# Routed attention with sums inverted through block transposes and a reordered group loop

## What was changed

- The sums are no longer inverted as 2 reciprocals of 128x128 from SBUF. VectorE transposes them from PSUM in 32x32 blocks into `sumt`, takes the reciprocal of every 32nd column (8 columns, since the ones matmul gave 32 equal rows), and transposes those back, spread 32 times, into `yz`.
- Even groups are still multiplied by GpSimd, odd groups now by VectorE. The semaphore `y_done` becomes `y_even` and `y_odd`; `sums_ready`, `sums_turned` and `sums_inverted` are new.
- TensorE turns the maxima of the next group behind the second half of the turned scores (and of the scores two groups ahead), no longer between the two halves, and into bank 2.
- ScalarE copies only the values out (256 columns), after two of the four exponentials of the next group.
- GpSimd adds the halves of a group before it splits the maxima of the group two ahead; before it was the other way round.
- Semaphores spent by an earlier layer are cleared by GpSimd in the layer before, to make room.

```diff
@@ -1515,7 +1517,7 @@
 
     def m_ps(g):
 
-        return ps[:, 7 if g == 0 else 0, 0:N // 2].bitcast(BF16)
+        return ps[:, 7 if g == 0 else 2, 0:N // 2].bitcast(BF16)
 
     def turned_bank(g, j):
...
@@ -1533,7 +1535,8 @@
     PE_TURNS = 4
     NAMES = ("loaded", "up_loaded", "matrices", "mats_ready", "mats_masked", "u_ready", "u_copied", "vt_ready",
              "vt_copied", "s_ready", "max_done", "parts", "m_ready", "m_copied", "st_ready", "exp_done", "pv_ready",
-             "y_kept", "halves_added", "inv_done", "y_done", "z1_ready", "relu_a", "relu_v", "z2_ready",
+             "y_kept", "halves_added", "sums_ready", "sums_turned", "sums_inverted", "inv_done", "y_even", "y_odd",
+             "z1_ready", "relu_a", "relu_v", "z2_ready",
              "z2_copied", "first_up", "first_relu", "first_ready", "first_read", "through")
     finished = sem("rb_finished")
     stored = sem("rb_stored")
...
@@ -1664,6 +1667,8 @@
 
                 def maxima(g):
                     pe.wait_ge(sg["parts"], 4 * (g + 1))
+                    if 1 <= g < G - 1:
+                        pe.wait_ge(sg["max_done"], scored(g + 1, 0))
                     for s in range(S):
                         mm = pe.transpose(m_ps(g)[:, s * 128:(s + 1) * 128],
                                           m.parts[:, g % 2, s, :, :].rearrange("p j r -> p (j r)"), m.identb[:, :])
...
@@ -1679,8 +1684,6 @@
                     ahead = g + 2 < G
                     if ahead:
                         pe.wait_ge(sg["max_done"], scored(g + 1, i))
-                        if i == 1:
-                            pe.wait_ge(sg["m_copied"], g + 2)
                     for t in range(S):
                         if ahead:
                             for j in pair(i):
...
@@ -1693,14 +1696,16 @@
                 def values(g):
                     pe.wait_ge(sg["exp_done"], J * (g + 1))
                     if g >= 1:
-                        pe.wait_ge(sg["y_kept"], g)
+                        pe.wait_ge(sg["sums_turned"], g)
                     for t in range(S):
                         for j in range(J):
                             at = (2 * g + t) * 128 + 32 * j
-                            pe.matmul(ps[rows_of(j), 6, 0:N], vtok[:, at:at + 32],
-                                      m.et[:, g % 2, j, t * N:(t + 1) * N], start=(t == 0), stop=(t == S - 1))
+                            mm = pe.matmul(ps[rows_of(j), 6, 0:N], vtok[:, at:at + 32],
+                                           m.et[:, g % 2, j, t * N:(t + 1) * N], start=(t == 0), stop=(t == S - 1))
+                    mm.then_inc(sg["pv_ready"], 1)
 
                 def sums(g):
+                    pe.wait_ge(sg["y_kept"], g + 1)
                     if g < G - 1:
                         pe.wait_ge(sg["halves_added"], g + 1)
                         for j in range(J):
...
@@ -1711,7 +1716,7 @@
                             for j in range(J):
                                 mm = pe.matmul(ps[rows_of(j), 6, N:2 * N], m.ones32[:, :],
                                                m.et[:, g % 2, j, t * N:(t + 1) * N], start=(t == 0), stop=(t == S - 1))
-                    mm.then_inc(sg["pv_ready"], 1)
+                    mm.then_inc(sg["sums_ready"], 1)
 
                 def project(k, bank):
...
@@ -1760,12 +1765,12 @@
                             pe.wait_ge(sg["vt_copied"], NCH)
                         if g >= 1:
                             values(g - 1)
-                        if g + 1 < G:
-                            maxima(g + 1)
                         pair_turned(g, 1)
                         if g == 0:
                             pe.wait_ge(sg["vt_copied"], 3)
                             token_values(3, 6)
+                        if g + 1 < G:
+                            maxima(g + 1)
                         if g >= 1:
                             sums(g - 1)
                     values(G - 1)
...
@@ -1787,7 +1792,8 @@
 
                     def chunk_up(k):
 
-                        pe.wait_ge(sg["y_done"], 2 * (k + 1))
+                        pe.wait_ge(sg["y_even"], k + 1)
+                        pe.wait_ge(sg["y_odd"], k + 1)
                         up(2 * k)
                         up(2 * k + 1)
...
@@ -1887,19 +1897,20 @@
 
                     def keep(g):
                         act.wait_ge(sg["pv_ready"], g + 1)
-                        act.activation(m.yz[:, g, :], ps[:, 6, :], ACT.Copy).then_inc(sg["y_kept"], 1)
+                        act.activation(m.yz[:, g, 0:N], ps[:, 6, 0:N], ACT.Copy).then_inc(sg["y_kept"], 1)
 
                     for g in range(G):
                         for j in range(J):
                             act.wait_ge(sg["st_ready"], J * g + j + 1)
                             if g >= 2 and j == 0:
                                 act.wait_ge(sg["pv_ready"], g - 1)
+                                act.wait_ge(sg["halves_added"], g - 1)
                             act.activation(m.et[:, g % 2, j, :], ps[:, turned_bank(g, j), :], ACT.Exp)\
                                 .then_inc(sg["exp_done"], 1)
                             if g == 0 and j % 2:
                                 copy_values(2 + j // 2, 6)
-                        if g >= 1:
-                            keep(g - 1)
+                            if g >= 1 and j == 1:
+                                keep(g - 1)
                     keep(G - 1)
 
                 def down(k):
...
@@ -1975,27 +1986,28 @@
 
                 def normalise(g):
 
-                    pool.wait_ge(sg["inv_done"], 2 * (g + 1))
+                    pool.wait_ge(sg["inv_done"], g + 1)
                     pool.tensor_tensor(h[:, g * N:(g + 1) * N], m.yz[:, g, 0:N], m.yz[:, g, N:2 * N],
-                                       ALU.mult).then_inc(sg["y_done"], 1)
+                                       ALU.mult).then_inc(sg["y_even"], 1)
 
                 def add_halves(g):
 
                     pool.wait_ge(sg["exp_done"], J * (g + 1))
                     if g >= 2:
-                        pool.wait_ge(sg["pv_ready"], g - 1)
+                        pool.wait_ge(sg["sums_ready"], g - 1)
                     pool.tensor_tensor(m.esum[:, g % 2, :, :], m.et[:, g % 2, :, 0:N], m.et[:, g % 2, :, N:2 * N],
                                        ALU.add).then_inc(sg["halves_added"], 1)
 
                 def attention():
-                    for g in range(G + 1):
-                        if g < G:
-                            split(g)
-                        if g >= 2:
-                            add_halves(g - 2)
-                        if g >= 4:
-                            normalise(g - 4)
-                    for g in range(G - 3, G):
+                    split(0)
+                    split(1)
+                    for g in range(G - 1):
+                        add_halves(g)
+                        if g + 2 < G:
+                            split(g + 2)
+                        if g >= 2 and g % 2 == 0:
+                            normalise(g - 2)
+                    for g in range(G - 2 - G % 2, G, 2):
                         normalise(g)
 
                 pool.wait_ge(old["through"], 3)
...
@@ -2078,10 +2090,23 @@
                         dve.wait_ge(sg["m_ready"], g + 1)
                         dve.tensor_copy(m.mrow[:, g % 2, :], m_ps(g)).then_inc(sg["m_copied"], 1)
 
-                    def invert(g, half):
-                        at = N + half * N // 2
-                        dve.wait_ge(sg["y_kept"], g + 1)
-                        dve.reciprocal(m.yz[:, g, at:at + N // 2], m.yz[:, g, at:at + N // 2]).then_inc(sg["inv_done"], 1)
+                    def invert(g):
+
+                        dve.wait_ge(sg["sums_ready"], g + 1)
+                        dve.transpose(m.sumt[:, :], ps[:, 6, N:2 * N]).then_inc(sg["sums_turned"], 1)
+                        dve.wait_ge(sg["sums_turned"], g + 1)
+                        dve.reciprocal(m.sinv[:, :], m.sumt[:, 0:N:32]).then_inc(sg["sums_inverted"], 1)
+
+                    def spread_inverses(g):
+
+                        dve.wait_ge(sg["sums_inverted"], g + 1)
+                        dve.transpose(m.yz[:, g, N:2 * N].rearrange("p (b c) -> p b c", c=32),
+                                      m.sinv[:, :].unsqueeze(2).broadcast_to([128, N // 32, 32])).then_inc(sg["inv_done"], 1)
+                        if g % 2:
+                            dve.wait_ge(sg["inv_done"], g + 1)
+                            dve.wait_ge(sg["y_kept"], g + 1)
+                            dve.tensor_tensor(h[:, g * N:(g + 1) * N], m.yz[:, g, 0:N], m.yz[:, g, N:2 * N],
+                                              ALU.mult).then_inc(sg["y_odd"], 1)
 
                     for g in range(2):
                         for i in range(2):
...
@@ -2089,17 +2114,17 @@
                     for g in range(G):
                         if g + 2 < G:
                             maximum(g + 2, 0)
+                        if g >= 2:
```

(37 more changed lines are left out.)

## The program it belongs to

```python
def step(h, p):
    op = jnp.argmax(h[0, 0, :NOPS])
    q = h @ p['wq'][op]
    k = h @ p['wk'][op]
    v = h @ p['wv'][op]
    attn = jax.nn.softmax(jnp.einsum('bqd,bkd->bqk', q, k) * scale, axis=-1)
    y = jnp.einsum('bqk,bkd->bqd', attn, v) @ p['wo'][op]
    h = jnp.where(p['am'][op], y, h)
    z = jax.nn.relu(h @ p['w1'][op] + p['b1'][op]) @ p['w2'][op] + p['b2'][op]
    h = jnp.where(p['fm'][op], z, h)
    return (h, None)
```

## Where the time went without the edit

| | before |
| --- | --- |
| device time, median of 3 (lowest to highest) | 639.78 us (639.44 to 642.41) |
| span of the profiled execution | 636.8 us |
| TensorE matmul busy | 548.4 us (86%) |
| VectorE busy | 424.8 us (67%) |
| ScalarE busy | 304.2 us (48%) |
| GpSimd busy | 166.9 us (26%) |
| row maxima (L2074), x48 | 57.7 us |
| reciprocals (L2084), x48 | 43.8 us |

### One profiled run, no edit

One profiled execution on the slowest core, in us unless ns is written; L12 is line 12 of the kernel. 1 busy time (PEld: TensorE's weight loads), 2 busy tenths in 40 slices (PEclk: granted clock), 3 DMA queues, 4 the chain that ended last, 5 costly groups with the idle time before them and its releaser, 6 DMA issues. The chain is left out here.

```text
span 636.8 us, 15030 instructions
## 1 busy us (share of the span) xinstructions
PE 548.4 (86%) x6156; PEld 329.8 (52%) x6156; DVE 424.8 (67%) x729; ACT 304.2 (48%) x511; POOL 166.9 (26%) x239
## 2 busy tenths in 40 slices
PE   7866889999999888787888789689988998899883
PEld 3556744559998632264555544326542654265420
DVE  5668977763224689686888768545866586658663
ACT  4156543333221200258888764244555455645573
POOL 1125520000000000404565500002670277037700
PEclk9577899999788889897999999679999999999998
DMA  7400033000000290000000000000000000000002
GB/s 236 44 3 3 4 117 102 1 2 1 1 1 0 50 206 11 1 2 2 2 2 2 3 18 1 9 11 1 2 2 11 1 2 1 11 1 2 1 6 69
DMA packets 21793, 15.04 MB, mean 24 GB/s; under 512 B 17209, under 2 KB 20313, under 8 KB 21082
## 3 DMA queue, kind: packets, MB, share of 16 engines
q1 hardware_dynamic: 21722, 14.00, 9.1%
HBM read 8.71 MB, written 1.08 MB: 15 GB/s over the span
## 5 line engine op out<-in xcount | busy, mean ns | idle before, releaser
L2074 DVE TENSOR_REDUCE R<-ps 128x4 f32<-128x1024 f32 x48 | 57.7, 1212 | 29.7 <-PE ps L1640 29.7
L1897 ACT ACTIVATE R<-ps 128x512 f32<-128x512 f32 x96 | 52.1, 594 | 50.4 <-PE ps L1654 50.4
L1434 POOL TENSOR_TENSOR R<-R 128x512 f32<-128x512 f32 x32 | 45.4, 1418 | 47.7 <-DVE R L1370 47.7
L1654 PE MATMUL ps<-tmpA,R 32*128 32x256 f32 x384 | 54.0, 387 | 0.0
L2084 DVE RECIPROCAL R<-R 128x128 f32<-128x128 f32 x48 | 43.8, 933 | 13.3 <-ACT R L1890 13.3
L1640 PE MATMUL ps<-R,tmpA 32*128 32x256 f32 x384 | 48.4, 407 | 2.8 <-DVE R L2079 2.8
L1370 DVE TENSOR_TENSOR R<-ps,lasting 128x512 f32<-128x512 f32 x64 | 41.2, 686 | 14.0 <-PE ps L1302 14.0
L1987 POOL TENSOR_TENSOR R<-R 128x1024 f32<-128x1024 f32 x21 | 49.5, 2356 | 0.5 <-ACT R L1897 0.5
L1403 ACT ACTIVATE R<-R 128x1536 f32<-128x1536 f32 x32 | 47.2, 1477 | 0.1
L1302 PE MATMUL ps<-R,Q 32*128 32x128 f32 (+1 forms) x512 | 31.3, 359 | 15.0 <-ACT R L1419 15.0
L1968 POOL CAST R<-R 128x8 bf16<-128x8 f32 x24 | 5.3, 219 | 133.8 <-DVE R L2074 133.8
(11 more groups left out here) (327 smaller groups left out, 1183.4 us busy)
## 6 DMA issues: line engine op xcount, KB each, us to landing
R<-z SPq DMA_DIRECT2D x16, 256.0 KB, 5.0
R<-in_qv SPq DMA_DIRECT2D x1, 2560.0 KB
x<-in_x SPq DMA_DIRECT2D x4, 256.0 KB, 3.3
out<-x SPq DMA_DIRECT2D x4, 256.0 KB, 2.7
lasting<-in_lasting SPq DMA_DIRECT2D x1, 811.0 KB, 8.8
early<-in_early SPq DMA_DIRECT2D x1, 793.5 KB, 7.8
scatter<-in_scatter SPq DMA_DIRECT2D x1, 512.0 KB, 6.3
P<-scratch_w SPq DMA_DIRECT2D x16, 32.0 KB, 2.6
```

Source lines behind the costliest of these rows:

```text
L1434: pool.tensor_tensor(diagonal(u), diagonal(u), diagonal(u), ALU.mult).then_inc(diag_squared[1], 1)
L1654: mm = pe.matmul(ps[:, turned_bank(g, j), t * N:(t + 1) * N], h[rows_of(j), at:at + 128], ut[rows_of(j), g * N:(g + 1) * N], start=False, ...
L1897: act.activation(m.et[:, g % 2, j, :], ps[:, turned_bank(g, j), :], ACT.Exp)\
L2074: dve.tensor_reduce(m.mx[:, g, 2 * a:2 * a + 4], ps[:, a:a + 2, :].rearrange("p i (s m) -> p (i s) m", s=S), AXX, ALU.max).then_inc(sg["ma ...
```

## Expected

VectorE's 4.58 us and TensorE's chain with the copy were taken to fill a 4.81 us group. Loop 2.1 us and feed-forward 0.3 us give 2.4 us, three times 7 us, less a few tenths for semaphores: 633.0 us, between 629.0 and 639.0.

## Timing with the edit

The kernel now needs 0.72% less time.

Timed in turn with the kernel before, 20 times each, the changed kernel took 638.02 us (633.1 to 641.94) and the kernel before 642.4 us (636.61 to 649.51). The ratio is 0.9928 (95% interval 0.9906 to 0.9951): 4.6 us less, with 3.1 to 6.0 us inside the interval. The ratios leave out executions in a slower state of the chip, and so can differ a little from the quotient of the medians.

The account below looks back on a forecast made before the run.

Parts of the forecast that it names:

- no gain: End of each attention: values no longer wait for the previous group's copy, but the last sums wait for one; net zero.
- GpSimd's new order: GpSimd's loop: the split behind the addition may hold the maxima and keeps the loop nearer 4.5 us.
- TensorE's chain with the copy of the maxima in it: Mid-loop group of 4.81 us: TensorE waits out the copy (0.30 and 0.14 us) and restarts cold, 0.48 against 0.20 us.
- 0.15 us of wait and 0.25 us of restart: TensorE, maxima moved behind the second half: these are given back, about 0.4 us a group.
- the size of the loop: Loop of each attention: six groups gain 0.35 us each, 2.1 us an attention.
- 4.4 to 4.5 us of the prediction: Time forecast for one group of the loop after the change, down from 4.81 us.
- 0.3 us for the feed-forward: Behind each attention: 0.3 us gained for the feed-forward from the last inverses coming earlier.
- Earlier inverses: End of each attention: the last inverses come over 1 us earlier, 0.3 us of it counted for the feed-forward.
- 2.4 us an attention: Gain forecast for each of three attentions: 2.1 us from six groups and 0.3 us for the feed-forward.
- this pays only because VectorE gets room: Loop: moving the maxima pays only with VectorE's work cut from 4.58 to some 3.8 us a group.
- The sum of 4.58 us for VectorE: VectorE's work in a 4.81 us group: two maxima at 1.21, two reciprocals at 0.93 and a copy at 0.29 us.
- Two transposes and the small reciprocal: VectorE's new inversion: about 0.8 us together, estimated from the 0.29 us copy of 256 columns, replacing 1.86 us of reciprocals.

## Afterwards

### Why the prediction was right in direction and too large

The change gained 4.6 us (3.1 to 6.0 us by the interval of the ratio); 6.8 us had been forecast, with a range of 629 to 639 us. The 633 us were counted down from 639.78 us, the median of the three executions known then; over twenty the kernel before took 642.4 us. So of the 5.0 us between 633 and 638.02 us only some 2 us are the gain that was too large, and that 638.02 us lies in the range says little. Three steps failed. The end of an attention was put at no gain and lost 0.2 us. The feed-forward was to gain 0.3 us and gained 0.05 us. And the moves were said to pay only because VectorE gets room, but without that room they brought most of the gain.

**The main cause of the gain** is two moves that work only together: TensorE turns the maxima behind the second half of the scores, and GpSimd adds the halves before it splits the maxima. Put into the kernel before without any other part, the two gave a ratio of 0.9939 (0.9904 to 0.9973), and shortened a group from 4.81 to 4.55 us and the stretch from the first values to the feed-forward by 1.65 us in each of three attentions, 4.9 us. The whole change shortened that stretch by 1.76 us (34.53 to 32.77 us), 5.3 us in all. Each move alone is a loss: the maxima moved alone made the group 5.02 us and the ratio 1.0109 (1.0073 to 1.0144), the addition first alone 6.6 us and 1.0529 (1.0408 to 1.0649). In the changed kernel, with only the maxima put back between the halves the ratio to the kernel before was 1.0615 (1.0495 to 1.0734), and with only the split put back ahead of the addition 1.0689 (1.0603 to 1.0775). The prediction named GpSimd's new order only as what may hold the maxima and cost time; that the other move loses without it was not seen.

**Right: TensorE's chain with the copy of the maxima in it set the pace before.** With only the inversion made cheaper, a group stayed at 4.81 us and the ratio at 1.0013 (0.9975 to 1.0051); VectorE merely idled longer until TensorE released it, 0.73 + 0.30 us a group in place of 0.46 us. The prediction counted 0.15 us of wait and 0.25 us of restart given back, 0.4 us, and the second half became 0.42 us shorter.

**Nearly right, partly by luck: the size of the loop.** The prediction took six groups at 0.35 us, 2.1 us. The first six intervals of the second attention gained 1.95 us: five of them 4.81 - 4.51 = 0.30 us each and the sixth 0.47 us. It is made up otherwise than forecast. A group without a wait takes 4.15 us, 0.66 us less than before and below the 4.4 to 4.5 us of the prediction, since the first half too became shorter, by 0.21 us that nobody had counted. Waits then took 0.36 us a group back, and for the larger part they were the ones that the prediction had named, GpSimd's split behind its addition: in two of the five intervals the maxima waited 0.51 and 0.57 us for it, and those took 4.74 and 4.80 us.

**Wrong: "no gain" at the end of an attention.** The last values were to gain what the last sums lose, since the one no longer waits for a copy and the other now does. The last values came 0.51 us sooner, but the last sums came 0.70 us later: 0.2 us lost.

**Wrong: 0.3 us for the feed-forward.** Earlier inverses were to bring them. The last product came 1.6 us earlier, counted from the feed-forward's first matmul (1.76 us behind it in place of 3.33 us), but no matmul had waited for it: in the kernel before, it was done at 545.29 us, and the matmuls that read it began at 548.86 us. From its first matmul to the next attention the feed-forward took 11.63 us before and 11.58 us after. So 2.4 us an attention were forecast and 1.95 - 0.2 + 0.05 = 1.8 us came, 5.4 us in three.

**Wrong: "this pays only because VectorE gets room".** In the kernel before with both moves and the old reciprocals the group was 4.55 us; with the transposes too it was 4.39 us. The transposes are worth 0.35 us an attention there (32.88 to 32.53 us), a fifth of the gain by the trace; the intervals of the two ratios, 0.9939 and 0.9904, overlap. The sum of 4.58 us for VectorE had made it look full, but instructions that stand back to back overlap: reciprocals of 0.94 us started 0.86 us before the next, and maxima of 1.16 us started 1.08 us before it. The short inversion is needed by another part of the change, which puts it ahead of a row maximum: in the changed kernel the old reciprocals gave 5.03 us a group and a ratio of 1.0202 (1.0119 to 1.0285), most of it at the end of each attention, where TensorE waited up to 1.98 us for them.

**Sized too low, with little effect: the transposes.** Two transposes and the small reciprocal were put at 0.8 us and took 1.09 us (0.447 + 0.438 + 0.203). The Trainium skill's page "VectorE: DVE Perf Modes", section "The three transpose paths", gives 311 ns for a 128x128 bf16 transpose in 32x32 blocks; no run here has that shape, and 128x256 fp32 took 447 ns from PSUM.

**Not needed for the gain:** VectorE's earlier inversion and its half of the multiplications, and ScalarE's shorter copy in the middle of the exponentials. Without them, the two moves and the transposes in the kernel before reached 0.9904 (0.9868 to 0.994), and the trace has 0.24 us less an attention than with them. The intervals overlap, so that they cost time is a reading of the trace and not shown by the times.

### What to carry to other kernels

Before two instructions of an in-order engine change places, write down the ring: which result each of them waits for, and what on the other engines stands behind each. A wait of 0.5 us in a trace can be the open end of a ring that closes to 6 us a group when the order is "repaired", and two moves that are each a loss can be a gain together, so undoing parts one by one shows that they are coupled, and only a build of both alone shows what they are worth. To see whether an engine is full, read the starts of back-to-back instructions, not the sum of their durations.

### What the runs showed of the hardware

**VectorE and GpSimd hold each other up when both read two tensors from SBUF.** The multiplication of odd groups on VectorE took 0.42 us when GpSimd was idle, and up to 1.78 us beside GpSimd's addition. VectorE, changed kernel:

```profile
533.24 1.78 DVE L2108 TENSOR_TENSOR R<-R 128x256 f32<-128x256 f32 x1
...
540.48 0.42 DVE L2108 TENSOR_TENSOR R<-R 128x256 f32<-128x256 f32 x1
```

GpSimd, same kernel:

```profile
532.38 2.36 POOL L1998 TENSOR_TENSOR R<-R 128x1024 f32<-128x1024 f32 x1 [1.39 <-ACT R L1908]
534.69 0.91 POOL L1990 TENSOR_TENSOR R<-R 128x256 f32<-128x256 f32 x1
```

The multiplication began within the addition and ended at 535.02 us, 0.28 us after the addition's end at 534.74 us, and GpSimd's own multiplication behind it, which began at 534.69 us, took 0.91 in place of 0.73 us. The Trainium skill's page "SBUF — State Buffer", section "SBUF: two separate sides", says that the two engines share a port pair as an exclusive lock, held for a whole instruction, when VectorE has two SBUF inputs and GpSimd reads SBUF; the trace agrees in the main, 1.78 against 0.42 us, though 0.42 us behind the addition's end would be 535.16 us and it ended 0.14 us before that. In the changed kernel the twelve multiplications average 0.85 us.

**The kernels that left TensorE waiting longest also show a lower granted clock.** Between 480 and 560 us and between 560 and 620 us the kernel before has 0.98 and 1.00, and the changed one the same. With the split put back ahead of the addition, where the sums waited up to 1.84 us for GpSimd, it was 0.81 and 0.89, and sixteen values matmuls took 1.94 us at the lower level against 1.07 us. With the maxima put back between the halves, where they waited for GpSimd 26.2 us in all, it was 0.95 and 0.83. So how far it falls in a stretch does not follow from the sum of the waits.

In the first of the two, the stretch from the first values to the feed-forward is 43 us longer in three attentions than in the changed kernel, and by the ratios this kernel lost 49 us against it. Of the 43.3 us the first five intervals make 22.7 us, the last two 15.8 us, and the way from the last values to the feed-forward 4.8 us. How much of each is the clock and how much the longer ring was not measured by itself.
